# Expert rows of a mixture-of-experts layer added straight into the output in DRAM

## The edit

The output tensor is first written with the value after attention (`xs`, 1 MB, two stores). Each block's rows are multiplied by their choice weight as VectorE copies them out of PSUM, and GpSimd's indirect transfer adds them to the token's row of the output. The adds are serialised: each waits until the one before it has landed, since two blocks may hold the same token. The weights in block order come from one-hot matmuls (three bf16 parts of each weight) at block 1 and block 8. Row 0 of each of the first eight blocks is sent to a small table apart for the constants. The constants' part is computed in PSUM beside blocks 12 to 15, copied over `xs`, and added to the output by two transfers of 512 KB in the same serial order, behind the adds of blocks 12 and 13. All of the collection at the end, and the separate path of the last two blocks, is gone.

```diff
-        y_table = nc.dram_tensor("y_table", [ROWS_Y, D], F32, kind="Internal").ap()
-        w_table = nc.dram_tensor("w_table", [P * TOPK * T, 1], F32, kind="Internal").ap()
+        y0_table = nc.dram_tensor("y0_table", [N_EXP, D], F32, kind="Internal").ap()
+        out_rows = out.rearrange("b l n -> (b l) n")
...
         def slot_free(engine, i, u):
             if not static(i):
-                engine.wait_ge(scattered[u], 8 * (i - u) - 32)
+                before = i - 2
             elif i >= 4:
-                engine.wait_ge(scattered[Y_SLOT[i]], 16)
+                before = Y_SLOT.index(Y_SLOT[i])
+            else:
+                return
+            if isinstance(before, int) and before < NS:
+                engine.wait_ge(y0_sent[before], 16)
+            if isinstance(before, int) and before <= CONST_BEHIND:
+                engine.wait_ge(added, 16 * adds_with(before))
+            else:
+                engine.wait_ge(added, 16 * before + 48)
...
# SyncE, ahead of the load of weight quarter 18
                 if q == 18:
+                    sp.wait_ge(x2_ready, T)
+                    for h in range(2):
+                        sp.dma_start(out[2 * h:2 * h + 2, :, :].rearrange("b (p j) n -> p b j n", p=P),
+                                     xs[:, 4 * h:4 * h + 4, :]).then_inc(base_sent, 16)
                     sp.wait_ge(gathered[0], 16)
...
# SyncE, at the end
-            for k, q in [(k, q) for k in range(TOPK) for q in range(T // 2)]:
-                r0 = 1 + k * SECOND + 2 * q * P
-                sp.dma_start((y_in, y_in2)[k][:, 2 * q:2 * q + 2, :],
-                             y_table[r0:r0 + 2 * P, :].rearrange("(p t) n -> p t n", p=P)).then_inc(in_y[k][q], 16)
-            for q in range(T // 2):
-                sp.wait_ge(out_ready, q + 1)
-                sp.dma_start(out.rearrange("b (p j) n -> p b j n", p=P)[:, q, :, :],
-                             y_in[:, 2 * q:2 * q + 2, :]).then_inc(out_sent, 16)
-            sp.wait_ge(out_sent, 16 * (T // 2))
+            sp.wait_ge(base_sent, 32)
...
# GpSimd
                 wait(y_ready, i + 1)
+                if not isinstance(i, int) or i > 0:
+                    wait(added, 16 * adds_with(i) - 16)
                 hold(i if static(i) else NS + u)
                 nc.gpsimd.indirect_dma_start(
-                    out=y_table, out_offset=bass.IndirectOffsetOnAxis(ap=rows, axis=0),
-                    in_=ysb[:, y_slot(i, u), :], in_offset=None, bounds_check=ROWS_Y - 1,
-                    oob_is_err=False).then_inc(scattered[y_slot(i, u)], 16)
+                    out=out_rows, out_offset=bass.IndirectOffsetOnAxis(ap=rows, axis=0),
+                    in_=ysb[:, y_slot(i, u), :], in_offset=None, bounds_check=TOK - 1,
+                    oob_is_err=False, compute_op=ALU.add).then_inc(added, 16)
+
+            def add_constants(h):
+                wait(const_out, 4 * h + 4)
+                wait(added, 16 * (CONST_BEHIND + 1 + 2 * h))
+                nc.gpsimd.dma_start(out[2 * h:2 * h + 2, :, :].rearrange("b (p j) n -> p b j n", p=P),
+                                    xs[:, 4 * h:4 * h + 4, :], accum_op=ALU.add).then_inc(added, 16)
...
             put(2 * jl - 2, 0)
-            with pool.If(2 * jl + 1 < used):
-                put(2 * jl - 1, 1)
-            for q in range(T // 2):
-                wait(first_scaled, q + 1)
-                nc.gpsimd.tensor_tensor(out=y_in[:, 2 * q:2 * q + 2, :], in0=y_in[:, 2 * q:2 * q + 2, :],
-                                        in1=xs[:, 2 * q:2 * q + 2, :], op=ALU.add).then_inc(first_added, 1)
+            put(2 * jl - 1, 1)
+            put(2 * jl, 0)
+            with pool.If(2 * jl + 1 < used):
+                put(2 * jl + 1, 1)
+            wait(added, 16 * used + 32)
+            hold(0)
...
# VectorE
             def y_copy(i, u):
                 dve.wait_ge(y_done, i + 1)
                 slot_free(dve, i, u)
-                nc.vector.tensor_copy(ysb[:, y_slot(i, u), :], bank[4 + u][:, 0:D]).then_inc(y_ready, 1)
+                w = w_of[:, i:i + 1] if isinstance(i, int) else w_of[:, bass.ds(i, 1)]
+                nc.vector.tensor_scalar(ysb[:, y_slot(i, u), :], bank[4 + u][:, 0:D], w, None, ALU.mult).then_inc(y_ready, 1)
...
             xT_copy(0, 0)
-            low(12)
+            weights_of_choices()
+            parts_of_weights()
+            weights_at(ohw_first, oh_first.rearrange("p k t e -> p (k t) e"), N_EXP)
             xT_copy(1, 1)
-            low(13)
+            dve.wait_ge(ohw_ready, 3)
             hidden_low(0, 0, 0)
-            ahead = {0: (15,), 1: (18,), 2: (20,), 3: (22,), 4: (25,), 5: (26,), 6: (30,)}
+            ahead = {0: (12, 13, 15), 1: (18,), 2: (20,), 3: (22,), 4: (25,), 5: (26,), 6: (30,)}
...
+            def weights_of_rows(a, b, sums, done):
+                n = b - a
+                dve.wait_ge(w_codes_done, done)
+                step(nc.vector.tensor_copy(w_of[:, a:b], sums[:, 0:n]))
+                step(nc.vector.tensor_tensor(out=w_of[:, a:b], in0=sums[:, n:2 * n], in1=w_of[:, a:b], op=ALU.add))
+                step(nc.vector.tensor_tensor(out=w_of[:, a:b], in0=sums[:, 2 * n:3 * n], in1=w_of[:, a:b], op=ALU.add))
...
# TensorE
+            def weights_of_codes(to, at, ready):
+                pe.wait_ge(ohw_ready, ready)
+                for kt in range(TOPK * T):
+                    last = mm(to, ohr[:, kt, :], at[:, kt, :, :].rearrange("p n e -> p (n e)"), start=(kt == 0),
+                              stop=(kt == TOPK * T - 1))
+                last.then_inc(w_codes_done, 1)
...
+            pair(JS, (lambda: weights_of_codes(bank[4][:, D + REST:D + 4 * REST], ohw_rest, 6), None))
+            pair(JS + 1, (cat_tr, None), copied=True)
+            pair(JS + 2, (lambda: constants_of(0), lambda: constants_of(2)))
+            pair(JS + 3, (lambda: constants_of(4), lambda: constants_of(6)))
```

More of the change, by code:

```diff
@@ L222, in flamingo_moe_kernel @@
         aside = [bank[2 + u][:, 2 * P:4 * P] for u in range(2)]
-        tile_of = [aside[u][:, 0:T] for u in range(2)]
         ident = cst[:, C_ID:C_ID + P]
@@ L265, in flamingo_moe_kernel @@
         used_ready = sem("used_ready")
-        scattered = [sem(f"scattered{s}") for s in range(4)]
+        added, base_sent = sem("added"), sem("base_sent")
+        y0_sent = [sem(f"y0_sent{e}") for e in range(N_EXP)]
+        ohw_ready, w_codes_done = sem("ohw_ready"), sem("w_codes_done")
+        const_done, const_out = sem("const_done"), sem("const_out")
         tr_x, xT_ready, h_done, gelu_done, h_ready, y_done, y_ready = [
@@ L271, in flamingo_moe_kernel @@
                              "out_sent")]
[L272 to L278, removed]
         DVE_QUARTERS = (4, 5, 10, 11, 12, 13, 15, 17, 18, 19, 20, 22, 24, 25, 26, 28, 29, 30, 31)
@@ L344, in y_slot, with adds_with @@
             return Y_SLOT[i] if static(i) else u
[L346 to L349, removed]
+        CONST_BEHIND = 12
+        def adds_with(i):
+            if isinstance(i, int) and i <= CONST_BEHIND + 1:
+                return i + 1 + (i > CONST_BEHIND)
+            return i + 3
         def slot_free(engine, i, u):
             if not static(i):
-                engine.wait_ge(scattered[u], 8 * (i - u) - 32)
+                before = i - 2
             elif i >= 4:
-                engine.wait_ge(scattered[Y_SLOT[i]], 16)
+                before = Y_SLOT.index(Y_SLOT[i])
[7 more added lines that the diff above has]
+                engine.wait_ge(added, 16 * before + 48)
         def tokens_in(i, u):
@@ L419, in _, with send_y0 @@
             jl, odd = last_pair(sp), odd_blocks(sp)
[L420 to L424, removed]
+            def send_y0(e):
+                sp.wait_ge(y_ready, e + 1)
+                sp.dma_start(y0_table[e:e + 1, :], ysb[0:1, Y_SLOT[e], :]).then_inc(y0_sent[e], 16)
+            send_y0(NS - 2)
+            fetch_w1(JS + 1, 0)
+            send_y0(NS - 1)
+            for e in range(NS):
+                sp.wait_ge(y0_sent[e], 16)
+            for g in range(len(PARTS_B)):
+                sp.dma_start(cb[CAT * g:CAT * g + N_EXP, :], y0_table).then_inc(in_cb, 16)
+            fetch_w1(JS + 1, 1)
             for u in range(2):
                 fetch_w1(JS + 2, u)
[L427 to L431, removed]
             with sp.Fori(JS + 3, JN - 1) as j:
@@ L568, in _ @@
             pool.wait_ge(used_ready, 1)
[L569 to L588, removed]
+            jl, used = last_pair(pool), used_blocks(pool)
+            for j in range(JS, JS + 4):
+                for u in range(2):
+                    refill(2 * j + 2 + u, u, 2 * j + u, 16 * (j - 1))
+                    put(2 * j - 2 + u, u)
+                    if j == JS + 3:
+                        add_constants(u)
             with pool.Fori(JS + 4, JN - 1) as j:
@@ L739, in _ @@
                     hidden_high(i, i % 2, half)
+                    if half == 0 and i >= 2:
+                        act.wait_ge(y_ready, i - 1)
```

(154 more changed lines are left out.)

87 lines of the change are left out of this document (23 added, 64 removed).

## The computation

```python
# x: 4 x 256 tokens of width 256; first a cross attention with a residual, then the part below
x = x + jnp.tanh(g_xattn[0]) * xattn(_layernorm(x), ctx_1024, ...)
x = x + jnp.tanh(g_ffn[0]) * ffn(_layernorm(x), ...)

def ffn(x, rw1, rw2, w1, b1, w2, b2):          # 8 experts, hidden 1024, TOP_K = 2
    logits = _gelu(x @ rw1) @ rw2
    wgt, idx = jax.lax.top_k(jax.nn.softmax(logits, axis=-1), TOP_K)
    out = jnp.zeros_like(x)
    for e in range(8):
        Ye = _gelu(x @ w1[e] + b1[e]) @ w2[e] + b2[e]
        Ce = _gelu(b1[e]) @ w2[e] + b2[e]      # what an expert adds for a token not routed to it
        for k in range(TOP_K):
            mask = idx[..., k] == e
            active = jnp.any(mask).astype(x.dtype)
            out = out + active * wgt[..., k:k + 1] * jnp.where(mask[..., None], Ye, Ce)
    return out
```

## Where the time went without the edit

| | us |
|---|---|
| median of 3 runs | 174.07 (173.62 to 176.47) |
| the profiled execution's own time | 173.72 |
| its span | 171.9 |
| PE, DVE, ACT, POOL busy | 154.6, 121.0, 118.6, 114.5 |
| mean granted TensorE clock | 0.997 of full |
| last matmul of the last block's down projection, end | 160.7 |
| last store of the output, issue | 166.7 to 169.6 |

### Its profile

The page is one execution under the profiler, slowest core; times in us unless marked ns, Lnnn a source line. Parts: engine busy times, 40 slices in busy tenths (PEclk is TensorE's granted clock), DMA queues, the critical chain, the costliest instruction groups (busy, mean ns, idle before and its releaser), DMA issues.

```text
span 171.9 us, 5193 instructions
## 1 busy us (share of the span) xinstructions
PE 154.6 (90%) x1729; PEld 131.2 (76%) x1730; DVE 121.0 (70%) x298; ACT 118.6 (69%) x282; POOL 114.5 (67%) x168
## 2 busy tenths in 40 slices
PE   6789999997889699999988999999999999989940
PEld 1348976853378699999976998999999998978730
DVE  3478699999889889988994355386556757333493
ACT  3396786889958987999985374657565665558700
POOL 0199978899798899998993634564487575220930
PEclk9999999999999999999999999999999999999998
DMA  4999999895138829998319575467547864507706
GB/s 155 413 365 370 375 385 374 265 285 207 31 80 274 296 72 311 389 316 274 117 41 384 180 278 198 185 259 291 224 189 251 304 215 160 235 3 242 252 8 240
DMA packets 20501, 40.80 MB, mean 237 GB/s; under 512 B 2581, under 2 KB 11263, under 8 KB 20482
## 3 DMA queue, kind: packets, MB, share of 16 engines
q1 hardware_dynamic: 17664, 34.24, 55.7%
q0 software_dynamic: 1936, 4.73, 8.3%
q10 hardware_dynamic: 882, 1.58, 2.5%
HBM read 24.79 MB, written 4.60 MB: 171 GB/s over the span
## 4 chain that ended last, share of the span: by engine, by line
PE 42%; POOL 22%; DVE 14%; issue 10%; DMA 6%; SPq 1%; ACT 1%; DVEq 1%; POOLq 1%
POOL w_lo L462 10%; POOL probT L497 7%; PE bank L1439 5%; PE bank L1452 5%; PE bank L1448 5%; PE bank L1449 5%; PE bank L1441 5%; PE bank L1440 5%; DMA w_hi<-y_table 3%; POOL y_table L516 3%; PE bank L1298 2%; DVE w_lo L803 2%; PE bank L1315 2%; DMA cfT<-in_ctx_turned 2%; PE bank L1291 2%
## 5 line engine op out<-in xcount | busy, mean ns | idle before, releaser
L723 ACT ACTIVATE bank<-bank,b1T 128x128 f32<-128x128 f32 x152 | 42.3, 343 | 28.3 <-PE bank L1441 25.6
L1452 PE MATMUL bank<-w_hi,lnT 128*128 (+1 forms) x152 | 41.4, 273 | 0.0
L1448 PE MATMUL bank<-w_hi,cf 128*128 (+1 forms) x152 | 41.4, 273 | 0.0
L1449 PE MATMUL bank<-w_lo,cf 128*128 (+1 forms) x152 | 41.4, 273 | 0.0
L1072 DVE TENSOR_TENSOR lnT<-bank,cf 128x512 bf16<-128x512 f32 x38 | 26.1, 686 | 13.8 <-ACT cf L730 12.6
L1439 PE MATMUL bank<-cfT,stage 128*128 128x128 f16 x176 | 30.7, 219 | 1.1 <-issue 0.8
L1441 PE MATMUL bank<-cfT,stage 128*128 128x128 f16 x176 | 30.7, 219 | 0.0
L1440 PE MATMUL bank<-cfT,stage 128*128 128x128 bf16 x176 | 30.7, 219 | 0.0
L462 POOL TENSOR_TENSOR w_lo<-stage,w_hi 128x256 bf16<-128x256 f32 x36 | 29.4, 845 | 0.4
L803 DVE TENSOR_TENSOR w_lo<-stage,w_hi 128x1024 bf16<-128x1024 f32 x17 | 24.5, 1451 | 0.0
L1439 PE MATMUL bank<-cfT,w_hi 128*128 128x128 f16 x128 | 22.3, 219 | 2.3 <-POOL w_lo L462 0.8
(11 more groups left out here) (226 smaller groups left out, 348.3 us busy)
## 6 DMA issues: line engine op xcount, KB each, us to landing
stage<-in_w SPq DMA_DIRECT2D x26, 512.0 KB, 5.9
stage<-w_hi SPq DMA_DIRECT2D x11, 512.0 KB
stage<-w_lo SPq DMA_DIRECT2D x11, 512.0 KB
w_lo<-in_w SPq DMA_DIRECT2D x4, 512.0 KB, 9.2
xs<-in_x SPq DMA_DIRECT2D x2, 512.0 KB, 5.4
w_hi<-in_w SPq DMA_DIRECT2D x2, 512.0 KB, 10.4
stage<-y_table SPq DMA_DIRECT2D x4, 256.0 KB, 3.4
w_hi<-y_table SPq DMA_DIRECT2D x4, 256.0 KB, 5.4
```

The costliest lines, as they stand in the source:

```text
L723: last = nc.scalar.activation(h, h, ACT.Gelu, bias=bias)
L1448: mm(o, h_hi[:, u, c, :], w2_hi[:, ex, 1, c, :], start=(c == 0), stop=False)
L1449: mm(o, h_hi[:, u, c, :], w2_lo[:, ex, 1, c, :], start=False, stop=False)
L1452: last = mm(o, h_lo[:, u, c, :], w2_hi[:, ex, 1, c, :], start=False, stop=(c == HC - 1))
```

## Forecast, written ahead of the run

TensorE was taken to set the loop's pace. Some 4.5 us gained at the end, less 1.5 for matmuls and 1.5 for VectorE, left 1.5 faster; 1 us backlog and 2 us back for table reads followed: 171.5 us, range 167 to 177.

## On the chip

The kernel now needs 16.2% more time.

The changed kernel takes 202.32 us (median of ten runs, 200.14 to 204.03) against 173.85 us for the kernel before in the same comparison: 28.5 us slower. Executions of a kernel fall into a faster and a slower state, and among those in the faster one alone the ratio is 1.162, with a 95% interval of 1.155 to 1.169. The time lies outside the predicted range.

A forecast was written before the change was run, and what follows sets the result against it.

The forecast's parts named there:

- Some 4 us of new VectorE work: First stage, where VectorE is nearly full (9.24 us of 10): some 4 us added, 1.5 us let reach the end.
- No more than 1 us of it on average: Serial chain behind blocks 12 and 13: of the backlog from the constants' additions, at most 1 us counted on average.
- the backlog of some 13 us: Serial chain: backlog from the constants' two 512 KB additions, expected to drain mostly, not wholly, by the last block.
- The price of one: Constants' 512 KB additions in the serial chain: a plain load of that size lands in 5.9 us.
- 3.7 together: Serial chain in the loop: an add takes about 3.7 us, while blocks last 5.5 us.
- 1.5 us for matmuls: On a full TensorE: 32 small matmuls for the weights plus the constants add about 1.5 us net.
- The change removes those 11.2 us: End of the kernel: the 11.2 us of collection behind the last expert matmul, done at 160.7 us, go away.
- 6 to 7 back: Behind the last matmul: scaled copy, two serialised adds, preparation and landings take about 6 to 7 us; some 4.5 us gained.
- 3 us estimated: Accumulating landing at the end: 3 us, estimated from 2.11 us for the plain scatter.
- the wait for the neighbour: End of the kernel: two serialised adds that partly overlap earlier work, with 0.5 us of preparation each.
- The 2 us counted back for table reads: Transfer queues: second-choice table reads no longer load them, which gives 2 us back.
- The rival that I named: Accumulating landings of 5 us: serial chain sets the end from block 12, about 178 us; slower by over 2%: 0.18.

## Afterwards

### Why the prediction was wrong

The prediction was 171.5 us; it is 202.32 us. The main cause is two things that make up 16.0 us of the 28.5: VectorE's split of two weight quarters (512 KB pieces of the experts' weights) was moved behind new work, which held up the next weight loads, and two 512 KB additions of the constants stood in the serial chain of adds, which held up GpSimd's gathers and VectorE's row buffers. With the split put back in its old place and the two additions left out, the kernel took 186.32 us; alone, the first gave 7.6 us and the second 10.1 us. TensorE stood idle behind both, and behind a later split of weights by GpSimd, each time long enough for its granted clock to fall.

**Some 4 us of new VectorE work, of which 1.5 us were let reach the end.** The work's length was right: the choice weights took VectorE from 49.3 to 53.3 us. But the split of weight quarter 12 had been moved behind it, and the load of quarter 18, which goes into the same buffer of a ring of six, may only be issued when quarter 12 is split. SyncE issued its next transfer at 55.4 us instead of 49.9 us, and ScalarE stood idle for 9.5 us until quarter 18 was there. Block 0's rows came 9.9 us later than before; with the split alone put back 6.3 us of that were gone. This step failed because I counted busy time on an engine and not what waits for the instruction that is moved.

**The base stores had no term in the sum at all.** The 1 MB that is written to the output first was issued by SyncE ahead of quarter 18, and that load took 7.5 us. With the stores issued two quarters later it was ready 3.4 us after its issue, and the kernel took 199.41 us, 2.9 us less. With the stores in place but the split early it was ready after 4.3 us, so the two causes overlap; why the late load behind the stores takes as long as 7.5 us is not shown.

**"No more than 1 us of it on average" for the constants' additions.** The prediction let the backlog of some 13 us that they make in the chain drain behind them, since a block lasts longer than an add. They cost 10.1 us. The price of one was near (5.9 us, from a load of the same size; the additions took 7.5 and 6.1 us), and so was the backlog. What failed is the claim that the backlog drains: an add is 0.7 us of preparation and 3.2 to 5.9 us of landing (median 4.0) where I had estimated 3.7 together, and blocks last 5.5 to 5.7 us, so it drains by about one microsecond a block. And the backlog stops the loop while it lasts. GpSimd, waiting for the first addition and for block 13's add, issued the gather of a later block only at 169.3 us, and TensorE stood idle for 5.8 us until it had landed, at 173.9 us. VectorE's copy of block 15 waited 9.3 us for the second addition, because its wait counts both additions where only block 13's add was needed. By the trace a closer count would have freed VectorE but not TensorE; it was not tried.

**The serial order also stops GpSimd.** The prediction put this cost at the end of the kernel only. With the weights and the additions repaired, GpSimd still stood idle for 4.2 us between the adds of blocks 2 and 3, and its own last split of a weight quarter came behind that. TensorE waited 4.1 us for it and then ran at half clock. Issuing two gathers ahead of block 3's add took the span from 184.6 to 181.0 us.

**TensorE and the constants.** I added 1.5 us for matmuls. What mattered was that TensorE waits for VectorE: the constants' algebra stands on VectorE in two unbroken stretches (121.7 to 125.6 us and 135.9 to 139.0 us), and behind them TensorE stood idle for 2.5 and 1.7 us ahead of the constants' transposes and products. The kernel before spread the first stretch over blocks 9 to 11. Its second stood unbroken too (139.6 to 142.5 us), yet the next copy came 5.9 us after the last, against 7.7 us in the changed kernel; so length alone does not explain that one. Leaving the whole computation out took the span from 181.0 to 176.7 us, TensorE's and ScalarE's share included; about 1.6 us of it come from a lower clock that the kernel with the computation had from 114 to 118 us (granted 0.59).

**"The change removes those 11.2 us" and gives 6 to 7 back.** These are the reads, sums and stores behind the last matmul. The removal is true, but what took its place is as long. From the start of the last block's copy at 189.7 us to the end at 200.6 us there are 10.9 us: 0.5 the copy, 2.0 until the add before has landed, 0.7 preparation, 3.8 landing, and 3.9 from that landing to the end of the span. The landing was mis-sized (3 us estimated), the wait for the neighbour was taken as overlapped, and the last term was missing. With ScalarE instead of GpSimd closing the program that last term was 1.9 us. The 2 us counted back for table reads that no longer load the queues were not tested by themselves; the weight loads landed later than before, in 7.8 us against 5.9 in the median.

How much of a landing is latency was not measured here. The Trainium skill, "DMA: Bandwidth & Descriptors", section "Anatomy of one DMA — SWDGE (gpsimd) path", says that a transfer issued by GpSimd has a fixed cost of about 2.0 us, mostly the wait for the write's receipt; by its fit 128 KB would take an estimated 2.3 us. The shortest plain scatter here landed in 2.4 us, which agrees, and the median in 3.5; the adds took 3.2 us at least and 4.0 in the median. The same page's "Rules for kernel authors" say that two accumulating transfers to the same bytes must be ordered by a wait; no run here left those waits out.

**The rival that I named** was accumulating landings of 5 us, with 178 us. Its mechanism, a serial chain that holds VectorE's row buffers from block 12 on, is near to what happened, but not through the row adds: they landed in 4 us, and with the two additions of the constants left out no copy waited for an add (with the split put back too, one did, for 1.6 us). It was the 512 KB additions that held the buffer of block 15. Its time was still 24 us short, since it had neither the weight loads, nor the late gathers, nor the clock.

**The clock.** From 61 to 66 us, where TensorE waited for block 0, it was busy for 0.12 us, and from 64 to 73 us the granted clock was 0.50. From 168 to 174 us TensorE did little (0.11 us busy between 170 and 174); from 174 to 177 us the granted clock was 0.50, which is 1.2 GHz, and matmuls started 0.21 us apart instead of 0.11. The same happens from 102 to 105 us (granted 0.64), behind a stretch, 96 to 100 us, in which TensorE was busy for 1.55 us. The kernel before has 1.00 in all these stages. The Trainium skill, "TensorE: Matmul & The Clock Gate", "Part 1: The HAM clock gate", says that the clock falls after idleness and returns with activity; the trace agrees.

Added up by spans, the two large repairs give 16.0 us of 28.7, the order on GpSimd 3.6, the constants' computation 4.3 (about 1.6 of it by the lower clock), and the end on ScalarE about 2 (by the trace alone). Some 3 us are left. The base stores may be a part of them: with all of these repairs block 0 still came 4.6 us later than before, or more, but no run moved the stores as well.

### What to carry to other kernels

When an instruction is moved, ask first which transfers its semaphore releases: here a release that came 6.3 us later (55.4 against 49.1 us) cost 6.3 us at block 0 and 7.6 us in all, whatever the busy shares are. A transfer that must wait for the one before it costs its full landing each time (4.6 us here, against 1.0 us of issue for a plain scatter), so count that chain against the block time with every large transfer that is put into it. An engine that waits for each landing in its program's order also issues everything behind the wait late, and the gathers that it holds back can stop TensorE. Work taken off the end of a kernel is a gain only by what its replacement's latency leaves: here 11.2 us of reads, sums and stores became 10.9 us of one copy, two adds' landings and 3.9 us behind the last of them.

### What the runs showed that was not expected

- The end of the span lies 3.9 us behind the last landing when GpSimd holds the last wait, and 1.9 us when ScalarE does (traces, one execution each).
- An accumulating indirect transfer occupies GpSimd for 1.6 us, a plain one for 1.0 us, both for 128 rows of 1 KB; the landings are 4.0 and 3.5 us in the median.
- Moving 1 MB of stores behind two loads made the weight quarter that had stood behind them ready 6.0 us earlier and the kernel only 2.9 us faster.
